# Node tables read and written in runs of seven neighbouring nodes, with node keys from a division by 7

## What was changed

Node n now lies in partition (n div 7) mod 128, group n div 896, and is number n mod 7 of its group: the seven nodes that a partition has in a group are neighbours in memory, 1,792 bytes in one piece instead of seven pieces of 256. The views of `correction`, `summed`, `x` and `result` follow, and so do the keys. A division by 7 is a multiplication by 1/7, a shift of the value and a rounding by adding and subtracting 1.5 * 2^23. The sources' keys are made over 125 x 3200 numbers, the destinations' over 128 x 123.

```diff
--- before.py
+++ after.py
@@ -30,7 +30,6 @@
 COLS = E // P
 W = -(-N // P)
 NPAD = W * P
-LASTROWS = N - (W - 1) * P
 D, A, HID = 64, 32, 128
 ROW = A + 1
 GT = 4
@@ -48,6 +47,8 @@
 SCHUNKS = len(SSIZES)
 SW = 7
 STEPS = W // SW
+LAST = (STEPS - 1) * SW * P
+FULL, REST = divmod(N - LAST, SW)
 
 
 TP, TC = 125, 25
@@ -71,7 +72,7 @@
 FAR = 32768.0
 BIG = 3.4e38
 EPS = 1e-5
-assert sum(SSIZES) == COLS
+assert sum(SSIZES) == COLS and FULL < P and REST
 assert E % P == 0 and SUPER % 2 and SCHUNKS % 2 and STEPS * SW == W and RT % 2 == 0
 assert LOW - 1 + P * (FIRST[1] - 1) <= 2048 and (SUPER - 1) * ST + FIRST[1] >= COLS and SUPER > BLOCKS
 assert LAG % 2 == 0 and P * LAG >= COLS - 1 + SW * P and LATE % 2
@@ -119,7 +120,7 @@
         summed = [dram(f"summed{k}", (NPAD, D)) for k in range(2)]
 
         def node_view(t):
-            return t.rearrange("(w l) f -> l w f", l=P)
+            return t.rearrange("(g l k) f -> l g k f", l=P, k=SW)
 
         def edge_view(t, first=0):
             return t[first:first + E, :].rearrange("(p j) f -> p (j f)", p=P)
@@ -199,6 +200,9 @@
         comb_s = area(6400, TC, 4 * P, dt=BF16)
         comb_dst = area(6400, TC, 2 * P)[:, :, P:2 * P]
         low_t = area(12800, TC, P, dt=I32)
+        src_f = area(0, TC, P)
+        sevens_f = area(12800, TC, P)
+        sevens_i = area(16000, TC, P, dt=I32)
         tile_hot = areas(16000, 4, 1600, P, TC, dt=BF16)
         got = areas(22400, 4, 256, 4 * P, dt=BF16)
         got_dst = [area(22400 + 256 * k, 2 * P)[:, P:2 * P] for k in range(4)]
@@ -303,8 +307,7 @@
         tile_of = sb("tile_of", [P, BLOCKS])
         tile_row = sb("tile_row", [P, BLOCKS], I32)
         dst_of = sb("dst_of", [P, BLOCKS + 1])
-        dst_int = sb("dst_int", [P, BLOCKS], I32)
-        dst_part = pair("dst_part", [P, BLOCKS], I32)
+        dst_part = pair("dst_part", [P, BLOCKS])
         DU = 2 * PAIRS
         DP = -(-BLOCKS // DU) * DU
         dst_key = pair("dst_key", [P, DP], BF16)
@@ -427,7 +430,7 @@
             sp.dma_start(by_src[0:1, :], sentinel[0:1, 0:ROW]).then_inc(s_init, 16)
             sp.dma_start(by_src[E + 1:E + 2, :], sentinel[0:1, 0:ROW]).then_inc(s_init, 16)
             with sp.Fori(0, STEPS) as s:
-                sp.dma_start(node_view(correction)[:, bass.ds(s * SW, SW), :],
+                sp.dma_start(node_view(correction)[:, bass.ds(s, 1), :, :].rearrange("l g k f -> l (g k) f"),
                              nothing[0][:, :, :]).then_inc(s_init, 16)
 
             sp.wait_ge(p_kept, 1)
@@ -463,9 +466,10 @@
                 for k in range(GT):
                     sp.wait_ge(b_scat[r][k], 16 * (SUPER if k < members(SUPER - 1, r) else SUPER - 1))
             sp.wait_ge(s_xpad, 1)
-            sp.dma_start(xs[:, 0:W - 1, :],
-                         x[0:(W - 1) * P, :].rearrange("(w l) f -> l w f", l=P)).then_inc(s_x, 16)
-            sp.dma_start(xs[0:LASTROWS, W - 1, :], x[(W - 1) * P:N, :]).then_inc(s_x, 16)
+            sp.dma_start(xs[:, 0:W - SW, :].rearrange("l (g k) f -> l g k f", k=SW), node_view(x[0:LAST, :])).then_inc(s_x, 16)
+            sp.dma_start(xs[0:FULL, W - SW:W, :],
+                         x[LAST:LAST + FULL * SW, :].rearrange("(l k) f -> l k f", k=SW)).then_inc(s_x, 16)
+            sp.dma_start(xs[FULL:FULL + 1, W - SW:W - SW + REST, :], x[LAST + FULL * SW:N, :].unsqueeze(0)).then_inc(s_x, 16)
             sp.wait_ge(s_init, INIT)
             sp.dma_start(edge_key[:, 2:3], by_src[2:E + 2, :].rearrange("(p j) f -> p j f", p=P)[
                 :, COLS - 1, A:A + 1]).then_inc(c_next, 16)
@@ -490,18 +494,18 @@
                     if mode or not at_start(g):
                         sp.wait_ge(m_cat, mode * STEPS + g - 1)
                     sp.dma_start(corr[h][:, :, :],
-                                 node_view(table)[:, bass.ds(g * SW, SW), :]).then_inc(m_corr[h], 16)
+                                 node_view(table)[:, bass.ds(g, 1), :, :].rearrange("l g k f -> l (g k) f")).then_inc(m_corr[h], 16)
                 return load
 
             def result_store(g, h, i):
                 sp.wait_ge(m_done, 2 * STEPS + g + 1)
                 if at_end(g, STEPS):
-                    sp.dma_start(out[g * SW * P:(W - 1) * P, :].rearrange("(w l) f -> l w f", l=P),
-                                 res[h][:, 0:SW - 1, :]).then_inc(m_store[h], 16)
-                    sp.dma_start(out[(W - 1) * P:N, :], res[h][0:LASTROWS, SW - 1, :]).then_inc(m_store[h], 16)
+                    sp.dma_start(out[LAST:LAST + FULL * SW, :].rearrange("(l k) f -> l k f", k=SW),
+                                 res[h][0:FULL, :, :]).then_inc(m_store[h], 16)
+                    sp.dma_start(out[LAST + FULL * SW:N, :].unsqueeze(0), res[h][FULL:FULL + 1, 0:REST, :]).then_inc(m_store[h], 16)
                 else:
-                    sp.dma_start(out[0:(W - 1) * P, :].rearrange("(w l) f -> l w f", l=P)[
-                        :, bass.ds(g * SW, SW), :], res[h][:, :, :]).then_inc(m_store[h], 16)
+                    sp.dma_start(node_view(out[0:LAST, :])[:, bass.ds(g, 1), :, :].rearrange("l g k f -> l (g k) f"),
+                                 res[h][:, :, :]).then_inc(m_store[h], 16)
 
             def counts_in(q, b, h):
                 early = 2 * (b == 0) if at_start(b) else 0
@@ -589,7 +593,7 @@
             paired(pool, SUPER, scatter)
 
 
-            pool.wait_ge(s_x, 32)
+            pool.wait_ge(s_x, 48)
             pool.wait_ge(s_w, WLOAD)
             nc.gpsimd.tensor_tensor(xs[:, :, :], xs[:, :, :], b2_s[:, :].unsqueeze(1).to_broadcast([P, W, D]),
                                     ALU.add).then_inc(s_xb, 1)
@@ -1093,10 +1097,16 @@
             op.then_inc(j_numbers, 1)
 
             dve.wait_ge(p_src, 16)
-            link(V.tensor_scalar(low_t[0:TP, :, :], src_t[0:TP, :, :], P - 1, None, ALU.bitwise_and))
+            link(V.tensor_scalar(src_f[0:TP, :, :], src_t[0:TP, :, :], 1.0, None, ALU.add))
+            link(V.tensor_scalar(sevens_f[0:TP, :, :], src_f[0:TP, :, :], 1.0 / SW, -(SW + 1) / (2.0 * SW), ALU.mult, ALU.add))
+            link(V.tensor_scalar(sevens_f[0:TP, :, :], sevens_f[0:TP, :, :], 1.5 * WHOLE, None, ALU.add))
+            link(V.tensor_scalar(sevens_i[0:TP, :, :], sevens_f[0:TP, :, :], -1.5 * WHOLE, None, ALU.add))
+            link(V.tensor_scalar(low_t[0:TP, :, :], sevens_i[0:TP, :, :], P - 1, None, ALU.bitwise_and))
             V.tensor_copy(comb_s[0:TP, :, 0:P], low_t[0:TP, :, :]).then_inc(s_low, 1)
-            link(V.tensor_scalar(src_t[0:TP, :, :], src_t[0:TP, :, :], 7, None, ALU.logical_shift_right))
-            V.tensor_scalar(comb_s[0:TP, :, P:2 * P], src_t[0:TP, :, :], 1.0, None, ALU.add).then_inc(s_low, 1)
+            link(V.scalar_tensor_tensor(src_f[0:TP, :, :], sevens_i[0:TP, :, :], SW / P - SW, src_f[0:TP, :, :],
+                                        ALU.mult, ALU.add))
+            V.scalar_tensor_tensor(comb_s[0:TP, :, P:2 * P], low_t[0:TP, :, :], -SW / P, src_f[0:TP, :, :],
+                                   ALU.mult, ALU.add).then_inc(s_low, 1)
             dve.wait_ge(p_load, 16)
             V.tensor_copy(comb_dst[0:TP, :, :], dst_t[0:TP, :, :]).then_inc(p_kept, 1)
 
@@ -1146,11 +1156,17 @@
             link(V.tensor_tensor(tile_of[:, :], inc_all[:, :], ps_small[0][:, 0:BLOCKS], ALU.add))
             link(V.tensor_tensor(dst_of[:, 1:BLOCKS + 1], inc_f[:, :], tile_of[:, :], ALU.subtract))
             V.tensor_copy(tile_row[:, :], tile_of[:, :]).then_inc(p_index, 1)
-            link(V.tensor_copy(dst_int[:, :], dst_of[:, 1:BLOCKS + 1]))
-            link(V.tensor_scalar(dst_part[0][:, :], dst_int[:, :], P - 1, None, ALU.bitwise_and))
-            link(V.tensor_scalar(dst_part[1][:, :], dst_int[:, :], 7, None, ALU.logical_shift_right))
-            link(V.tensor_copy(dst_key[0][:, 0:BLOCKS], dst_part[0][:, :]))
-            link(V.tensor_scalar(dst_key[1][:, 0:BLOCKS], dst_part[1][:, :], 1.0, None, ALU.add))
+            sevens, groups = dst_part
+            link(V.tensor_scalar(sevens[:, :], dst_of[:, 1:BLOCKS + 1], 1.0 / SW, -(SW - 1) / (2.0 * SW), ALU.mult, ALU.add))
+            link(V.tensor_scalar(sevens[:, :], sevens[:, :], 1.5 * WHOLE, None, ALU.add))
+            link(V.tensor_scalar(sevens[:, :], sevens[:, :], -1.5 * WHOLE, None, ALU.add))
+            link(V.tensor_scalar(groups[:, :], sevens[:, :], 1.0 / P, -(P - 1) / (2.0 * P), ALU.mult, ALU.add))
+            link(V.tensor_scalar(groups[:, :], groups[:, :], 1.5 * WHOLE, None, ALU.add))
+            link(V.tensor_scalar(groups[:, :], groups[:, :], -1.5 * WHOLE, None, ALU.add))
+            link(V.scalar_tensor_tensor(dst_key[0][:, 0:BLOCKS], groups[:, :], -float(P), sevens[:, :], ALU.mult, ALU.add))
+            link(V.scalar_tensor_tensor(inc_all[:, :], sevens[:, :], -float(SW), dst_of[:, 1:BLOCKS + 1], ALU.mult, ALU.add))
+            link(V.scalar_tensor_tensor(inc_all[:, :], groups[:, :], float(SW), inc_all[:, :], ALU.mult, ALU.add))
```

(11 more changed lines are left out.)

## The computation

```python
# layer 0: edge numbers gathered by source node
seg_sum = segment_sum(edge_attr, src, N)
seg_max = where(cnt > 0, segment_max(edge_attr, src, N), 0)
seg_mean = seg_sum / maximum(cnt, 1)
h = relu(concat([seg_sum, seg_max, seg_mean, u[0]]) @ W1 + b1)
x = layernorm(x + h @ W2 + b2)
# layer 1: twice, s and d being the edges plus one loop for each node
#   dis = rsqrt(deg of d);  out[d] += (h @ W)[s] * dis[s] * dis[d]
h = relu(gcn(x, V1, c1))
x = layernorm(x + gcn(h, V2, c2))
```

## Baseline

| | before |
|---|---|
| time, median of 3 runs | 7601.82 us (7588.05 to 7611.21) |
| profiled execution | 7605.96 us, span 7604.2 us |
| busy: PE, DVE, POOL, ACT | 5240.1, 4850.4, 3567.8, 3115.0 us |
| DMA packets | 1169794, of them 966540 under 512 B |
| moved | 1625.39 MB, mean 214 GB/s |
| window 5250 to 6450 us, most of the first neighbour pass | PE busy 1122.97 us of 1200, DMA share 0.90, 346 GB/s |
| window 6450 to 7604 us, the second neighbour pass | PE busy 1077.47 us of 1154, DMA share 0.90, 353 GB/s |
| SP's waits for the scatter into `summed`, 5250 to 7604 us | 200.3 us in 26 waits at one line |

### Profiler output for the unedited kernel

One profiled execution on the slowest core, in us unless ns is written; L12 is line 12 of the kernel. 1 busy time (PEld: TensorE's weight loads), 2 busy tenths in 40 slices (PEclk: granted clock), 3 DMA queues, 4 the chain that ended last, 5 costly groups with the idle time before them and its releaser, 6 DMA issues.

```text
span 7604.2 us, 193391 instructions
## 1 busy us (share of the span) xinstructions
PE 5240.1 (69%) x61826; PEld 4479.9 (59%) x61826; DVE 4850.4 (64%) x8324; ACT 3115.0 (41%) x10686; POOL 3567.8 (47%) x3602
## 2 busy tenths in 40 slices
PE   5666666666666666666666620018999988999998
PEld 4555545545555554545555410006999988999998
DVE  8998888888888888888888459986111111112222
ACT  5777767776767776777767410001000000000000
POOL 3567777777777777777777740013110100111101
PEclk7678888888888888888888555556999999999999
DMA  2135555555555555555555336654998888999998
GB/s 83 45 95 156 166 158 156 155 155 158 164 157 155 155 155 165 161 155 155 155 154 171 88 98 273 277 219 165 388 364 331 343 315 312 366 377 362 361 354 325
DMA packets 1169794, 1625.39 MB, mean 214 GB/s; under 512 B 966540, under 2 KB 1064659, under 8 KB 1070230
## 3 DMA queue, kind: packets, MB, share of 16 engines
q1 hardware_dynamic: 1014230, 1038.86, 40.3%
q10 hardware_dynamic: 37872, 497.40, 16.5%
q0 software_dynamic: 116944, 78.84, 4.1%
HBM read 1048.36 MB, written 567.95 MB: 213 GB/s over the span
## 4 chain that ended last, share of the span: by engine, by line
PE 32%; DMA 20%; DVE 15%; issue 14%; POOL 8%; ACT 7%; ACTq 2%; SPq 1%; DVEq 0%; POOLq 0%
PE ps L1018 21%; DVE arena L1339 7%; POOL by_src L584 6%; DMA arena<-in_edge_attr 6%; DMA arena<-counts 5%; DMA arena<-comb 4%; ACT arena L696 3%; DVE arena L1120 3%; PE ps L905 3%; DMA by_src<-arena,rank 3%; DVE arena L1130 3%; ACT arena L675 2%; PE ps L894 2%; DMA summed<-arena,dst_to 1%; PE ps L872 1%
## 5 line engine op out<-in xcount | busy, mean ns | idle before, releaser
L584 POOL DMA_INDIRECT by_src<-arena,rank x3125 | 3010.7, 963 | 1013.8 <-issue 851.3
L1120 DVE TENSOR_TENSOR arena<-ps,arena 128x1568 bf16<-128x1568 bf16 (+3 forms) x2490 | 2467.6, 1040 | 208.0 <-PE ps L905 207.0
L1018 PE MATMUL ps<-arena 128*128 128x192 bf16 x24108 | 2062.3, 248 | 110.7 <-issue 51.5
L1018 PEld LDWEIGHTS ps<-arena 128*128 128x128 bf16 x24108 | 2019.2, 99 | 133.2 <-issue 72.6
L696 ACT CAST arena<-ps 128x392 bf16<-128x392 f32 x3936 | 1845.3, 498 | 12.3 <-issue 2.3
L905 PE MATMUL ps<-arena 128*128 128x98 bf16 x15744 | 1466.3, 230 | 87.2 <-ACT arena L696 46.2
L894 PE MATMUL ps<-arena 128*128 128x98 bf16 x3125 | 733.8, 235 | 1102.8 <-ACT arena L675 1072.6
L615 POOL DMA_INDIRECT summed<-arena,dst_to x246 | 243.3, 989 | 2125.6 <-DVE arena L1505 2093.9
L1498 DVE TENSOR_REDUCE arena<-ps 128x64 f32<-128x192 f32 x246 | 88.0, 358 | 1801.2 <-PE ps L1018 1801.2
L894 PEld LDWEIGHTS ps<-arena 128*128 128x128 bf16 x3125 | 318.8, 102 | 1457.4 <-ACT arena L675 1406.7
L905 PEld LDWEIGHTS ps<-arena 128*128 128x128 bf16 x15744 | 1032.6, 110 | 206.6 <-ACT arena L696 137.5
(11 more groups left out here) (229 smaller groups left out, 5722.7 us busy)
## 6 DMA issues: line engine op xcount, KB each, us to landing
arena<-counts SPq DMA_DIRECT2D x492, 1568.0 KB, 10.6
counts<-arena ACTq DMA_DIRECT2D x246, 1568.0 KB
arena<-comb SPq DMA_DIRECT2D x781, 128.0 KB
running<-arena ACTq DMA_DIRECT2D x15, 6112.0 KB, 24.2
by_src<-arena,rank POOLq DMA_INDIRECT x3125
arena<-in_edge_attr SPq DMA_DIRECT2D x781, 64.0 KB
arena<-by_src SPq DMA_DIRECT2D x15, 3151.5 KB, 24.7
arena<-dst_rows SPq DMA_DIRECT2D x246, 64.0 KB, 9.7
```

What stands on the lines that cost most here:

```text
L584: nc.gpsimd.indirect_dma_start(out=by_src, out_offset=bass.IndirectOffsetOnAxis(ap=rank[r][:, k:k + 1], axis=0), in_=rows[r][:, k, :], in_ ...
L1018: mm = nc.tensor.matmul(ps_out[h], half[h][z][:, k, :], ys[q][:, z * HZ + k, :], start=(z == 0 and k == 0), stop=(z == 1 and k == HZ - 1))
L1120: op = V.tensor_tensor(o[:, z * size:(z + 1) * size], columns[:, :, :].unsqueeze(1).to_broadcast([P, size, m, 2]), key(k).rearrange("p (k ...
```

## Timing with the edit

About level: a run takes 0.35% less time than it did.

The kernel after takes 7574.35 us (median of 20 executions, 7561.53 to 7595.87) against 7602.19 us before (20 executions, 7588.05 to 7619.44): ratio 0.9965, 95% interval 0.9959 to 0.9971, or 27.8 us less. That is a gain of 0.35%, small but clear of the noise. The profiled execution has a span of 7568.0 us, 36.2 us less than that of before.

What follows compares the result with a forecast made beforehand. The prediction saw three places with different limits: VectorE's key passes, GpSimd's pass over xs, and nearly always busy TensorE in the neighbour passes. +5 - 7 - 25 - 2 = -29 us, from 7601.8 to about 7573 us, range 7535 to 7602.

Steps and rivals of the forecast that it cites:

- the three small terms: Start +5 us, load of x before the scan -7 us, shorter loads of correction -2 us.
- the 25 us: Two neighbour passes: gain of 25 us, most of a microsecond for each of 42 transfers of summed and result.
- larger pieces in the neighbour passes: Neighbour passes: 28 loads of summed and 14 stores of the result in seven times fewer pieces, -25 us.
- thinner traffic: Neighbour passes: fewer pieces can win TensorE's 45.8 us of waits for counts and part of the matmuls' stretching.
- The stretching of matmuls: Neighbour passes: a part of it can be won; one 98-matmul piece took 9.81 us, its neighbours 8.25.
- the late issue of `counts`: Neighbour passes: SP's 200.3 us of waits for the scatter into summed stay, and with them late issues of counts.
- The gap before the scans: Load of x before the scan: SP held about 2 us, not 13.98; GpSimd's pass limits it: -7 us, not -12.
- The start: VectorE's key arithmetic: 9 to 16 us more, partly hidden in waits; +4 us, and +1 us for ten small passes.
- The first node steps: Shorter loads of correction give about -2 us.
- The way to no gain: Stalls on counts come from late issue behind scatter waits alone, and the start costs its full 10 us: 7603 us.

## Afterwards

### Why the prediction came out right, and where its reasons were off

The prediction was 7573 us, by a start that costs 5 us, 7 us won before the scans, 2 us in the first node steps and 25 us in the two neighbour passes. The kernel after takes 7574.35 us. The direction of every term was right. That the sum is off by only 1 us is in part luck: the three small terms were each off by 1 to 2 us and partly cancel, and the 25 us were a guess of most of a microsecond for each transfer, where the runs show other shares for loads and stores. Point by point:

**The main cause: larger pieces in the neighbour passes, right in size, incomplete in its reason.** With only the loads of `summed` and the stores of the result put back to pieces of 256 bytes, the kernel took 7605.5 us, ratio 1.0000 to the kernel before (0.9991 to 1.0010), where the kernel after has 0.9965: 0.35% of 7602 us, about 27 us, against 25 predicted. The traces put it lower and show the scatter: the two passes together took 2303.6, 2308.6 and 2303.8 us in the three profiled kernels with all pieces of 1,792 bytes, and 2320.2 and 2331.9 us in the two with 256. The prediction took the gain as thinner traffic, so that TensorE waits less for `counts` and its matmuls stretch less. Both are seen: from before to after the waits shrank from 45.8 to 38.4 us, and the neighbour matmuls' busy time from 2062.3 to 2054.2 us, 15.5 of the 16.6 us by which the passes got shorter; with the pieces put back they were 50.9 and 2068.4 us.

But the gain is not spread evenly over the 42 transfers. The first pass has loads only. Put back to 256 bytes it grew by 5.9 us, 0.4 us for each of 14 loads. The second, with 14 loads and 14 stores, grew by 22.4 us, which leaves 16.5 us, about 1.2 us a store; the pair before and after, read in the same way, gives 6.8 us, 0.5 us a store. Cut to 64 bytes, one load cost 2.6 us and one store 5.3 us.

**The stretching of matmuls is the clock, and it comes with the waits.** The prediction counted on a part of it without saying what it is: one piece of 98 matmuls took 9.81 us, its neighbours 8.25. In the kernel before, these two pieces, and behind them the granted clock in the stretch of the quick piece and in three stretches of the slow one:

```profile
7289.65 8.25 PE L1018 MATMUL ps<-arena 128*128 128x192 bf16 x98
...
7300.50 9.81 PE L1018 MATMUL ps<-arena 128*128 128x192 bf16 x98 [2.19 <-DMA arena<-counts]
```

The granted clock is the third figure from the end, the DMA share the second:

```profile
7289.65:7297.70 8.05, 8.05 (x100) 8.05 (x100) 3.39 (x8) 0.00 (x0) 0.97 (x1) 1.00 0.93 342
7300.50:7302.50 2.00, 2.00 (x13) 1.89 (x14) 0.00 (x0) 0.00 (x0) 0.00 (x0) 0.50 1.08 350
7302.50:7304.50 2.00, 2.00 (x19) 1.93 (x18) 0.00 (x0) 0.00 (x0) 0.00 (x0) 0.69 1.05 371
7304.50:7310.30 5.80, 5.80 (x73) 5.80 (x71) 0.00 (x0) 0.00 (x0) 0.00 (x0) 1.00 1.00 422
```

TensorE had waited 2.19 us for `counts`; then it was granted the lower level, 1.2 GHz, for the first 2 us, and the full 2.4 GHz from about 4 us on. The busy DMA engines are not what slowed it: their share was 1.00 in the last stretch too, at the full clock. Such a piece costs about 1.6 us on top of the wait. Behind waits for `counts` there were 5 such slow pieces before, 2 after, and 8 with the transfers put back to 256 bytes.

**What the prediction did not see: the pieces of a store hold the queue that issues the next loads.** It said that the late issue of `counts` would stay, being due to waits for the scatter into `summed`. Those waits did stay (200.3 and 199.4 us). But the second pass has another late issue. SP's timeline of the kernel before, around the store with the longest hold:

```profile
7220.05 0.41 SPq L503 DMA_DIRECT2D result<-arena  x1
7223.81 3.40 SPq L510 DMA_DIRECT2D arena<-dst_rows  x1
7227.48 4.26 SPq L514 DMA_DIRECT2D arena<-counts  x2
```

The issue of one small row behind the store holds SP for 3.40 us where 0.33 is usual (the median of the 246). Behind the 12 stores that such a row follows, it was 0.33 to 3.40 us before, 0.33 or 0.34 us after, and 1.07 to 3.00 us with the pieces put back. The same place in the kernel after:

```profile
7255.67 0.36 SPq L507 DMA_DIRECT2D result<-arena  x1
7259.53 0.34 SPq L514 DMA_DIRECT2D arena<-dst_rows  x1
7260.16 3.74 SPq L518 DMA_DIRECT2D arena<-counts  x2
```

Over the second pass, what these issues take above 0.33 us each adds up to 19.3 us before, 1.3 us after, and 26.4 us with the old pieces put back. With pieces of 64 bytes for the stores alone it was 130.4 us, of which part is regained, as the loads of `counts` behind such a hold are issued faster (0.85 us for two instead of 3.74). There the waits for `counts` in the second pass rose from 22.0 to 67.5 us and the busy time of TensorE from 1069.87 to 1092.72 us, together the 68.5 us by which the pass grew.

How much of the cost the held issue explains depends on the size of the pieces. The profile follows the work that ended last back, at each step to what released it. In this chain the issue of that row has 9.3% of the second pass, 110 us, with the stores alone in pieces of 64 bytes, against 0.1% in the kernel after: there the hold is on the way that sets the time. With the loads alone in pieces of 64 bytes it (the same issue) has 2.0% of the first pass, against 0.5% after, about 19 us more, while the pass grew by 41.5 us, 21.4 of them in waits for `counts` and 20.5 in TensorE's busy time. But with 256 bytes it has only 0.4% of the second pass, under 5 us, in the kernel before, and 0.2%, about 2 us, with the pieces of 256 bytes put back, where the waits for `counts` in that pass were 5.8 and 10.6 us longer than after. So for the change itself it is shown that the holds go away, and not that they carry most of a store's cost. No run moved the stores to another queue, so the shares of the hold and of thinner traffic stay open.

The Trainium skill, page "DMA: Bandwidth & Descriptors", section "Issuing engines are not separate DMA queues", says that the time the sequencer takes to initiate a DMA is usually small relative to the DMA itself. Here the store's own issue is small, 0.41 us for a store that landed after a median of 14.7 us, but with pieces of 64 bytes the issue behind it was held for 9.34 to 11.75 us where the stores landed after 16.5; the measurement decides. The same page, section "Specifications", states 512 bytes as the least size for full line rate; the traces agree in direction, with 1,792 bytes above it and 256 below: the loads of `summed` landed after a median of 3.1 us instead of 3.2 (3.6 with the pieces put back), those of `correction` after 2.5 instead of 2.8.

**The gap before the scans: right, -5.7 us for -7.** The small load that is issued behind the large one of `x` no longer holds SP for 13.98 us, and the prediction rightly did not count those 12 us in full. The first compare ends with GpSimd's pass over `xs` in both kernels, and GpSimd's pass starts 11.7 us after the first issue of `x` instead of 17.7. With the old load of `x` alone the stretch was 33.2 us again instead of 27.4. The compare of 128 x 100 numbers takes 9.56 us beside GpSimd's pass, and the later one of 128 x 191 numbers takes 0.50 us alone. The Trainium skill, "GPSIMD Engine Reference", section "Key points", says that GpSimd shares its SBUF interfaces with VectorE, with contention for instructions with two SBUF inputs; this compare has two, and the trace agrees.

**The start: about right, +3.6 us for +5.** The chain of key passes became 9.1 us longer (19.50 to 39.22 us instead of 19.88 to 30.49). The wait for the destinations hid 6.3 us of it. In five of six profiled kernels with the new arithmetic the seed of sorting came at 459.1 to 459.4 us, against 455.5 and 455.0 with the old; in the sixth, the kernel after itself, at 455.8.

**The first node steps: too large, -0.6 us for -2.** The loads of `correction` land in 2.5 us instead of 2.8, but GpSimd's issues of the gathers from `running` have 43% of the chain that is followed back from the work that ended last there (kernel before, 5085 to 5290 us), and the loads of `correction` are not among its larger parts.

**The part of the trace that was no effect.** The pair of profiles differs by 36.2 us, 8 more than the medians. Sorting accounts for 13.5 us of it, and kernels with the same sorting code spread over 4017.8 to 4040.8 us there. So +3.6, -5.7 and -0.6 leave about -25 us of the timed 27.8 for the passes, which agrees with the 27 us of the undone run within about 9 us to either side, by the intervals of the two ratios. The way to no gain that the prediction named, that thinner traffic frees nothing, is refuted by that run.

### What to carry to other kernels

A transfer cut into many small pieces can hold up what stands behind it in its issuing queue: look at the issue after it, and at which loads that delays, before you price it by its bytes. A wait of TensorE can cost twice, once by itself and once by the lower clock behind it. A saving counts where a stage has no slack: a 12 us shorter hold of SP gave under 6 us, as another engine's pass set the end. Two profiles can differ by more in an untouched stage than the change is worth, so divide the traces by stage and have several of the same code.

### What was not expected of the hardware

- The issue behind a store of 224 KB was held for 0.33 or 0.34 us with pieces of 1,792 bytes, 0.33 to 3.40 us with 256 and 9.34 to 11.75 us with 64, while the stores shown took 0.36 to 0.59 us to issue.
- A store cut into 3584 pieces instead of 128 cost 5.3 us and a load 2.6 us, the stores being at another place of SP's program than the loads.
- Behind the load of `x` in 12,416 pieces of 256 bytes, itself issued in 0.84 us, a small load held SP for 13.98 us; behind 1,664 pieces of 1,792 bytes, which carry 6% fewer bytes, it was 0.91 us, and 1.30 us for a second one. It looks like the same hold as behind the stores; no run tests that.
- A wait of TensorE of 2.19 us was followed by 2 us at a granted clock of 0.50, which made the next 98 matmuls take 9.81 us instead of 8.25.
- The stage of sorting, with code and data unchanged, spread over 23 us of about 4030 between executions and chips.
